# Shift matmuls of a fused attention and FFN kernel: one zero-padded full-height pair against two half-height tiles

## The diff under test

`em` holds one 128 x 128 block, in place of two padded with zeros. Each of the two shift matmuls takes 64 rows of it and the same 64 rows of `shift`, not all 128. GpSimd no longer clears `em`, and VectorE fills it with one copy, not two.

```diff
-        em = sb("em", [P, 2, P], F32R)
+        em = sb("em", [P, P], F32R)
...
-                pool.memset(em[:, :, :].bitcast(F32), 0.0).then_inc(sem["const_set"], 1)
...
                 def shifts(u):
                     pe.wait_ge(sem[f"shift_rows{u % 2}"], 32 * (u // 2 + 1))
                     if u == 0:
-                        pe.wait_ge(sem["em_set"], 2)
+                        pe.wait_ge(sem["em_set"], 1)
                     for b in range(2):
-                        pe.matmul(SB[b], em[:, b, :], shift[:, u % 2, :], start=False, stop=True, skip_group_check=True).then_inc(sem["shifted"], 1)
+                        rows = slice(64 * b, 64 * b + 64)
+                        pe.matmul(SB[b], em[rows, :], shift[rows, u % 2, :], start=False, stop=True, skip_group_check=True).then_inc(sem["shifted"], 1)
...
                 dve.wait_ge(sem["em_loaded"], 32)
-                dve.wait_ge(sem["const_set"], 5)
-                for b in range(2):
-                    rows = slice(64 * b, 64 * b + 64)
-                    dve.tensor_copy(em[rows, b, :], em_s[rows, :]).then_inc(sem["em_set"], 1)
+                dve.tensor_copy(em[:, :], em_s[:, :]).then_inc(sem["em_set"], 1)
```

## The program it belongs to

```python
def reference(x, ctx_512, Wq, w_kc_q, w_kc_kv, W_qr, W_kr, Wo, w1, w2):
    # x (64, 64, 256), ctx_512 (64, 64, 64); 16 heads of 128, latent size 64
    x = x + xattn(layernorm(x), ctx_512, ...)     # all float32
    x = x + ffn(layernorm(x), w1, w2)             # bitlinear -> gelu -> bitlinear
    return x

def xattn(hidden_q, kv_c, ...):
    q_r, k_r = ...                                # projections of x and of the roped context
    scores = einsum('bhsr,bhlr->bhsl', q_r, k_r)
    attn = softmax(scores, axis=-1)               # the row maximum is subtracted before exp
    ctx_c = einsum('bhsl,bld->bhsd', attn, kv_rope)
    return einsum('bhsd,hkd->bshk', ctx_c, w_kc_kv).reshape(b, s, H * K) @ Wo.T
```

## Baseline

| | |
|---|---|
| time, median of 3 | 403.03 us (402.5 to 403.09) |
| time of the profiled execution | 402.5 us |
| its span in the trace | 400.6 us |
| granted TensorE clock, mean | 1.0 |
| busy: TensorE matmuls | 380.5 us (95%) |
| busy: VectorE | 313.6 us (78%) |
| busy: GpSimd, ScalarE | 269.8 us, 267.2 us (67% each) |

### Profiler output for the unedited kernel

How to read it: one execution, slowest core, us unless ns; L and a number is a source line. 1 busy time by engine, 2 the same in 40 slices (tenths; PEclk the granted TensorE clock), 3 DMA queues, 4 the chain that set the end, 5 groups by cost and what they waited for, 6 DMA issues and landing times.

```text
span 400.6 us, 9056 instructions
## 1 busy us (share of the span) xinstructions
PE 380.5 (95%) x2954; PEld 289.7 (72%) x2954; DVE 313.6 (78%) x664; ACT 267.2 (67%) x487; POOL 269.8 (67%) x410
## 2 busy tenths in 40 slices
PE   9999989988999999999999999999999999898896
PEld 7778556667777787878787878787878777576675
DVE  0544978779879898888888888888888879897874
ACT  1255465343586868686868786868687776869792
POOL 2216817476476787878886777868686858685983
PEclk9999999999999999999999999999999999999999
DMA  8993344444213233342525252534334343445453
GB/s 220 375 375 161 111 149 134 134 133 122 87 37 81 69 92 98 94 108 71 131 70 133 69 133 69 128 74 108 97 87 110 75 114 75 132 91 134 111 107 106
DMA packets 62862, 48.11 MB, mean 120 GB/s; under 512 B 47712, under 2 KB 53216, under 8 KB 62432
## 3 DMA queue, kind: packets, MB, share of 16 engines
q1 hardware_dynamic: 62208, 44.00, 41.4%
q10 hardware_dynamic: 608, 3.54, 2.4%
HBM read 31.92 MB, written 4.46 MB: 91 GB/s over the span
## 4 chain that ended last, share of the span: by engine, by line
PE 61%; DVE 9%; DMA 8%; issue 7%; POOL 6%; SPq 6%; ACT 2%; POOLq 0%; ACTq 0%; DVEq 0%
PE ps L885 7%; PE ps L886 6%; PE ps L887 6%; PE hps L953 5%; PE hps L951 5%; PE hps L952 5%; PE ps L1010 5%; PE ps L941 5%; PE hps L904 5%; PE hps L1020 4%; DMA wq_s<-wq 3%; DMA rb<-rinv_d 3%; PE hps L931 2%; SPq L369 2%; DVE cr L1262 2%
## 5 line engine op out<-in xcount | busy, mean ns | idle before, releaser
L470 POOL TENSOR_TENSOR cl<-cr,ch 128x512 fp32r<-128x512 f32 x60 | 76.3, 1293 | 73.1 <-ACT ch L663 73.1
L647 ACT ACTIVATE qf<-ps 128x512 f32<-128x512 f32 x64 | 38.2, 598 | 71.8 <-PE ps L887 71.8
L885 PE MATMUL ps<-xh,ah 128*128 128x256 f32 x256 | 75.6, 295 | 0.3 <-ACT qf L647 0.3
L886 PE MATMUL ps<-xl,ah 128*128 128x256 f32 x256 | 72.0, 281 | 0.0
L887 PE MATMUL ps<-xh,al 128*128 128x256 f32 x256 | 71.9, 281 | 0.0
L951 PE MATMUL hps<-bh,ch 128*128 128x256 f32 x224 | 66.6, 297 | 0.0
L953 PE MATMUL hps<-bh,cl 128*128 128x256 f32 x224 | 63.1, 282 | 0.0
L952 PE MATMUL hps<-bl,ch 128*128 128x256 f32 x224 | 63.0, 281 | 0.0
L885 PEld LDWEIGHTS ps<-xh,ah 128*128 128x128 f32 x256 | 48.2, 188 | 17.1 <-issue 16.2
L663 ACT ACTIVATE ch<-cr 128x512 fp32r<-128x512 f32 x64 | 39.2, 632 | 21.6 <-DVE cr L1262 21.6
L1229 DVE TRANSPOSE_TENSOR_REDUCE red<-hps 128x16 f32<-128x512 f32 x64 | 41.7, 690 | 9.9 <-PE hps L904 9.4
(11 more groups left out here) (157 smaller groups left out, 875.5 us busy)
## 6 DMA issues: line engine op xcount, KB each, us to landing
rb<-rinv_d SPq DMA_DIRECT2D x64, 256.0 KB, 3.9
xs<-x SPq DMA_DIRECT2D x8, 512.0 KB, 4.3
out<-xs SPq DMA_DIRECT2D x32, 128.0 KB, 3.5
wq_s<-wq SPq DMA_DIRECT2D x2, 1024.0 KB, 14.3
w_s<-w_t SPq DMA_DIRECT2D x2, 1024.0 KB, 6.8
wo_s<-wo_t ACTq DMA_DIRECT2D x1, 2048.0 KB, 10.7
wk_a<-wk_t SPq DMA_DIRECT2D x2, 512.0 KB, 7.3
kvs<-kvn SPq DMA_DIRECT2D x8, 128.0 KB, 4.0
```

The costliest lines, as they stand in the source:

```text
L470: pool.tensor_tensor(cl[:, u % 2, :, b * S:(b + 1) * S], cr[:, :, b * S:(b + 1) * S], ch[:, u % 2, :, b * S:(b + 1) * S].bitcast(F32), ALU ...
L885: pe.matmul(o, ah[:, c, cols], xh[:, k % 2, c, :], start=(c == 0), stop=False)
L886: pe.matmul(o, ah[:, c, cols], xl[:, k % 2, c, :], start=False, stop=False)
```

## Expected

The prediction took TensorE, busy for 95% of the span, to bound the kernel. Per tile 0.18 + 0.23 + 0.13 = 0.54 us against 0.46, or 0.08 x 32 = 2.6 us more: 405.6 us, range 400 to 409.5.

## Timing with the edit

The edit cost 0.64% of the run time.

The changed kernel takes 405.2 us (median of 9 runs, 404.18 us the lowest) against 403.2 us before (median of 9 runs, 402.04 to 404.63). The ratio is 1.0064, with a 95% interval of 1.0036 to 1.0092: slower by about 2.6 us by the ratio, 2.0 us by the medians. One run of 524.2 us, with a granted TensorE clock of 0.657, is left out of the ratio.

The account below looks back on a forecast made before the run.

Parts of the forecast that it names:

- The gain: Shift step: the two 64-row matmuls run side by side at half the time, 0.23 us a tile instead of 0.46, saving 0.23.
- a pair that doesn't overlap: Shift step: case in which the two 64-row matmuls run one after the other; 0.23 x 32 on top, 413 us.
- Going in: Ahead of the shift pair: the first weight load after whole-array work isn't hidden, an estimated 0.18 us a tile.
- Coming out: Behind the shift pair: the load of the next, mostly bf16, whole-array line isn't hidden, an estimated 0.13 us a tile.
- the row that it leant on: Up matmuls after the scores: four take 1.00 us where two and two take 0.45 and 0.43, so 0.12 for the shape change.
- How much reaches the end: Whole kernel: what the shift step takes longer or shorter lands on the end nearly whole, counted over 32 tiles.
- The sum: Shift step per tile: 0.18 + 0.23 + 0.13 = 0.54 us against 0.46, or 0.08 x 32 = 2.6 us more.
- The strongest way to the other side: Shift step: halving rows alone holds no loads back, 32 x 0.23 = 7.4 us less, 395.6 us; chance of faster 0.21.

## Afterwards

### Why the prediction was right, and which steps of it missed

The forecast was 405.6 us, slower by 2.6 us; the changed kernel took 405.2 us, a ratio of 1.0064 (1.0036 to 1.0092). The main cause is the one forecast. Splitting the array for the two shift matmuls saves 0.23 us a tile, because two 64-row matmuls run side by side, and loses more than that on the changes of array shape: 0.19 us ahead of the pair, 0.09 to 0.15 behind it, and some 0.07 by a wait that the first of them brings about. In the middle of the kernel a tile takes 10.54 us, not 10.40. That the time came out within 0.4 us of the forecast is in part luck, as two of its steps missed in opposite directions.

- **The gain.** The two matmuls were expected to run side by side and to stream for 0.23 us where they took 0.46. With both put on the same 64 rows of the array the pair took 0.65 us in the chain, side by side 0.42: 0.23 us. Right. The kernel then took 408.49 us, not the 413 us that the prediction had for a pair that doesn't overlap.
- **Going in.** Put at 0.18 us. With an extra 256-column matmul on 64 rows among full-height ones, that matmul took 0.31 us, and 0.12 at full height: 0.19 us. Right.
- **Coming out.** Put at 0.13 us throughout. In front of the bf16 matmuls of the FFN's down part it was 0.09 us (0.98 against 0.89), in front of four float32 transposes, every fourth step, 0.15 us (0.59 against 0.44), and 0.19 in front of the full-height shift matmuls themselves, in the run with the extra matmul. The term was a little too large for most tiles: the row that it leant on, four up matmuls at 1.00 us, held 0.03 us of waiting, as they took 0.97 where TensorE came later to them. By these pieces a tile with the down pass behind the pair loses 0.05 us, not 0.08.
- **A wait that wasn't foreseen.** The weight load that is no longer hidden ahead of the pair also makes its first result late: that PSUM bank was ready 0.42 us after the matmul ahead of the pair, and 0.23 before. It isn't the running side by side that does it, since with both matmuls on the same 64 rows it was 0.42 us too, and ScalarE idled for 0.28 us. ScalarE, which takes the exponent of that bank, sat idle for 0.27 us where it had not, its gelu came that much later, and the up matmuls of every second step waited for the bank that the gelu frees: 1.15 us, not 1.00, or 0.07 us a tile. It was shown by putting a redundant 0.11 us matmul into TensorE's work ahead of that wait in every second step: in the changed kernel 12 steps took 126.47 us with it and 126.48 without, in the kernel before 125.52 and 124.84. This wait is about half of the 0.14 us that a step of the middle became longer by.
- **How much reaches the end.** The sum took 0.08 us times 32 tiles, as if every tile were bound by TensorE. In the trace the 17 steps of the middle, where TensorE is never idle, lose 2.15 us, the first 11 some 0.3 (0.6 in the run with the 64-row matmuls alone), and the last three lose nothing. A full-height matmul of 0.12 us added to each of the 32 tiles made the kernel 1.0013 of its time (0.9988 to 1.0039), 1.6 us at the most and not 3.8; in the first 11 steps it only took TensorE's idle time from 8.0 to 6.7 us. So the forecast of 2.6 us had too little a tile over too many tiles, and the two errors nearly cancelled.

The strongest way to the other side was that halving the rows alone costs no change of shape, with 395.6 us. It is excluded by the run with the extra matmul: on 64 rows 411.82 us, on 128 rows 402.88 us, 10.91 against 10.53 us a tile, 0.38 us for one change in and one out.

The constants have no part in it. With the 64-row matmuls alone, and the zero-padded weights, their memset and both copies kept, the kernel was at 1.0063 (1.0039 to 1.0087) of its time before.

What stays open: what sets the length of the first steps. It differs by some tenths of a microsecond from one profiled execution to the next, and no run here took it apart.

The Trainium skill, TensorEngine Tiling (Array Packing), section Tiling Modes, Key Properties, says that changing the tiling mode, other than just the tile, drains TensorE, and that different tiles work in parallel. The trace fits the first with 0.38 us for one change in and one out, which is the price and doesn't show the drain itself, and agrees with the second: 0.42 us for two passes in different row groups against 0.65 in the same one. The Trainium skill, TensorE: Matmul & The Clock Gate, section Part 3, says that a weight load is pulled ahead of running matmuls when it goes to a row group that doesn't conflict, or to the background weight buffer. Here a 0.19 us load of whole-array work is hidden behind whole-array work, which uses the same rows, at 0.12 us a matmul; where the shape of the array changes it stays visible for nearly its whole length.

### What to carry to other kernels

Before making a matmul shorter by using half of the array, look at the shape that its neighbours use: in this trace a switch cost 0.09 to 0.19 us each way, about the length of the next weight load, so that halving two 512-column matmuls (0.23 us saved) doesn't pay when they stand alone among whole-array ones. A weight load that is no longer hidden also delays the first result behind it, here by 0.19 us, even when the pair as a whole is done sooner; follow the reader of that result to the next buffer that it frees. And multiply a gain or a loss per tile only by the tiles in which the engine is saturated.

### What the hardware did that I had not expected

A divided pass pays by what comes behind it: the same pair of 64-row matmuls cost 0.09 us on a bf16 line whose loads take 0.10 us, and 0.15 us on fp32 transposes whose loads take 0.14 us.

TensorE's work isn't additive even at 94 or 95% busy: 0.11 us more work in every second step cost 0.68 us over 12 steps in one kernel and nothing in the other, in which a wait of every second step was 0.15 us longer.
